# Half as many transfers for the input and output of masked attention, each over 128 partitions

## The chip, the core and the metric

The kernel runs on one core of a Trainium2 chip. The core has a matrix engine (PE, with its weight loads shown as PEld), a vector engine (DVE), a scalar engine (ACT), GpSimd (POOL) and a sync engine (SP). SP only issues transfers here. The core has 16 DMA engines. The metric is the device time of one execution, in microseconds; lower is better.

## The reference, cut to what matters

Eight batches of 256 tokens with 512 features pass four sublayers. The change lies in the first one, grouped-query attention with a mask:

```python
x = x + _L0_xattn_ref(_layernorm(x, axis=-1), ctx_2048, mask_SxS2_bc0, mask_BxS2_bk0, ...)
x = x + _L0_ffn_ref(_layernorm(x, axis=-1), ...)
x = x + _L1_xattn_ref(_layernorm(x, axis=-1), ctx_2048, ctx_2048, L1_xattn_gamma)
x = x + _L1_ffn_ref(_layernorm(x, axis=-1), ...)
return x
```

Within the first line, 32 heads in 8 groups attend over 256 keys, and the result goes through an output projection with a bias `bo`.

## The kernel before

The kernel is written engine by engine: each engine has its own program, and semaphores order them. Four stages run one after another and hand their tokens over in DRAM (`x` to `x1`, `x2`, `x3`, `out`): `build_masked_attention` (0 to 614 us), the ternary feed-forward, the second attention, the gated feed-forward.

Masked attention works on one batch of 256 tokens at a time. A token's place in a tile follows from its number: token 4i + 2t + j lies in partition 64j + i of half t (t and j are 0 or 1). Three kinds of transfer move tokens of this stage, all on SP's queue:

- `a_xz` (line 175): the batch's `x` for the layer norm, loaded two batches ahead, once PE has transposed the previous contents. DVE takes its statistics (L461), POOL turns them into scale and shift (L276 to L281), ACT normalises (L333), PE transposes (L679).
- `a_xr` (line 244): the same `x` again, for the residual sum. It is loaded once the previous batch's `a_xr` has been stored. POOL adds `bo` to it (L315), DVE adds the projection (L538).
- the store of `a_xr` to `x1` (line 251), after L538.

SP's order in its loop over batches b is: load `a_xz` and the context of batch b+2; wait until all stores of batch b-1 have landed; load `a_xr` of batch b; `shift(b+1)` (the row maxima go through DRAM scratch, L211 and L213); `stack(b+2)` (keys and queries go through DRAM scratch, L186 to L205, and come back spread over partitions as `a_ks` and `a_qs`); store `a_xr` of batch b.

POOL's order in its loop is what matters beside it. For batch b it waits for the context of b+2 and splits it (L269, L271), waits for `a_xr` of b and adds `bo` (L315), computes the scales of b+2, and only then makes the first of four spread reciprocals of batch b (L289), which PE turns in group 3 of the batch's 8 head groups (L668):

```python
for b in range(BATCH):
    if b + 2 < BATCH:
        inputs(b + 2)
    pool.wait_ge(s["c_loaded"], 5 * DMA)
    pool.wait_ge(s["xr_loaded"], (b + 1) * QJ * DMA)
    for t in range(ST):
        g.tensor_tensor(xr[:, t, :], xr[:, t, :], keep["bo"][:], ALU.add)...
    if b + 2 < BATCH:
        scales(b + 2)
    for c in range(DC):
        spread(b, c)
```

DVE takes the statistics of batch b+2 in group 1 of batch b, ahead of the row maxima of groups 2 to 7 (L542). PE waits in group 2 for the stacked queries of the next batch (L755).

ACT has a queue of its own for transfers. On it come 32 loads of 768 KB of the ternary weights (`a_tern_stage`), four in each batch.

Of the kernel before, what the change touches and what calls it, by code (L numbers as in the profile page):

```python
# [14 lines left out]
BATCH, SEQ, D = 8, 256, 512  # L15
TOKENS = BATCH * SEQ
DC = D // P
ST = SEQ // P
# [11 lines left out]
DMA = 16  # L30
# [3 lines left out]
QJ = 4  # L34
QI = SEQ // QJ
# [7 lines left out]
def need(engine, semaphore, value):  # L43

    if isinstance(value, int) and value <= 0:
        return
    engine.wait_ge(semaphore, value)
# [22 lines left out]
def build_masked_attention(nc, io, keep, x_in, x_out):  # L70

    PARTS = (("wq", D), ("wk", KV), ("wv", KV), ("wo", D))
    ORDER = ("wk", "wv", "wq", "wo")
    W = sum(DC * n for _, n in PARTS)
    MU = 2 * GROUPS

# [7 lines left out]
    with ExitStack() as ctx:  # L84
        sb = lambda name, shape, dt: ctx.enter_context(nc.sbuf_tensor(name, shape, dt))
        ones_row = sb("ones_row", [P, P], BF16)
        xz = sb("a_xz", [P, ST, D], F32)
        xr = sb("a_xr", [P, ST, D], F32)
# [50 lines left out]
        s = {n: ctx.enter_context(nc.semaphore("a_" + n)) for n in names}  # L139
# [18 lines left out]
            at = PIECES * 3 * b + sum(THIRDS[:g])  # L158
            return [divmod(k, 3) for k in range(at, at + THIRDS[g])]

        def rows(dram, b, j):

            return dram[b * SEQ:(b + 1) * SEQ, :].rearrange("(i j) d -> j i d", j=QJ)[j]

        def place(tile, j):

            half = j % (QJ // ST)
            return tile[half * QI:(half + 1) * QI, j // (QJ // ST), :]

        @block.sync  # L170
        def _(sp):
            def inputs(n):
                need(sp, s["zt_done"], n)
                for j in range(QJ):
                    sp.dma_start(place(xz, j), rows(x_in, n, j)).then_inc(s["xz_loaded"], DMA)
                need(sp, s["ctx_split"], 2 * n)
                sp.dma_start(cf[:], io["ctx_t"][:, n * SEQ:(n + 1) * SEQ].rearrange("(c p) t -> p c t", p=P))\
                    .then_inc(s["ctx_loaded"], DMA)
# [29 lines left out]
            def shift(m):  # L208
                sp.wait_ge(s["mt_copied"], m + 1)
                need(sp, s["shift_loaded"], m * DMA)  # L210
                sp.dma_start(io["m_scr"], m_t[:]).then_inc(s["mt_out"], DMA)  # L211
                sp.wait_ge(s["mt_out"], (m + 1) * DMA)
                sp.dma_start(qs[m % 2][R_SHIFT:R_SHIFT + 2].rearrange("a h t -> a (h t)"),  # L213
                             io["m_scr"].rearrange("(a n) t -> a (n t)", a=2)).then_inc(s["shift_loaded"], DMA)

            inputs(0)
            for name in ORDER[:2]:
                sp.dma_start(stage[:, cols[name]].rearrange("p (c n) -> p c n", c=DC),
# [20 lines left out]
            for b in range(BATCH):  # L239
                if b + 2 < BATCH:  # L240
                    inputs(b + 2)
                need(sp, s["stored"], b * QJ * DMA)
                for j in range(QJ):
                    sp.dma_start(place(xr, j), rows(x_in, b, j)).then_inc(s["xr_loaded"], DMA)
                if b + 1 < BATCH:
                    shift(b + 1)
                if b + 2 < BATCH:
                    stack(b + 2)
                for j in range(QJ):
                    sp.wait_ge(s["x_updated"], ST * b + j // (QJ // ST) + 1)  # L250
                    sp.dma_start(rows(x_out, b, j), place(xr, j)).then_inc(s["stored"], DMA)
            sp.wait_ge(s["stored"], BATCH * QJ * DMA)

        @block.gpsimd
        def _(pool):
            g = nc.gpsimd
            g.memset(keep["ident_bf"][:], 0.0).then_inc(s["ident"], 1)
            g.memset(keep["ident"][:], 0.0).then_inc(s["ident"], 1)
            pool.wait_ge(s["ident"], 2)
            for m in (keep["ident_bf"], keep["ident"]):  # L260
                g.affine_select(out=m[:], in_=m[:], compare_op=ALU.not_equal, fill=1.0, base=0,
                                pattern=[[-1, P]], channel_multiplier=1).then_inc(s["ident"], 1)
            g.memset(keep["half"][:], -0.5).then_inc(s["ident"], 1)
            pool.wait_ge(s["ident"], 5)

            def inputs(n):
                pool.wait_ge(s["ctx_loaded"], (n + 1) * DMA)
                need(pool, s["kv_proj"], n)
                g.tensor_copy(c_hi[:], cf[:]).then_inc(s["ctx_split"], 1)  # L269
                pool.wait_ge(s["ctx_split"], 2 * n + 1)  # L270
                g.tensor_tensor(c_lo[:], cf[:], c_hi[:], ALU.subtract).then_inc(s["ctx_split"], 1)  # L271

            def scales(n):
                pool.wait_ge(s["stats_done"], 2 * ST * (n + 1))
                need(pool, s["z_ready"], ST * n)
                g.tensor_scalar(ve[:], mv[:, :, 1], LN_EPS, None, ALU.add).then_inc(s["rstd_done"], 1)  # L276
                pool.wait_ge(s["rstd_done"], 2 * n + 1)
                g.tensor_tensor(rstd[:], ve[:], keep["half"][:, 0:ST], ALU.pow).then_inc(s["rstd_done"], 1)
                pool.wait_ge(s["rstd_done"], 2 * n + 2)
                for t in range(ST):  # L280
                    g.tensor_scalar(nmr[:, t:t + 1], mv[:, t, 0:1], rstd[:, t:t + 1], -1.0, ALU.mult, ALU.mult)\  # L281
                        .then_inc(s["shift_done"], 1)

            def spread(b, c):

                k = DC * b + c
                pool.wait_ge(s["recip_done"], k + 1)
                need(pool, s["recip_turned"], k)
                g.tensor_copy(rb[:].rearrange("p t (n d) -> p (t n) d", d=HD),  # L289
                              r16[:].rearrange("p t (n o) -> p (t n) o", o=1).broadcast_to([P, ST * GROUPS, HD]))\  # L290
                    .then_inc(s["recip_spread"], 1)

            scales(0)
            inputs(0)
            for i in range(2):
                g.memset(v1[i][:], 0.0).then_inc(s["ident"], 1)
                g.memset(one[:, i, i * HD:(i + 1) * HD], 1.0).then_inc(s["ident"], 1)
                g.memset(one[:, i, (1 - i) * HD:(2 - i) * HD], 0.0).then_inc(s["ident"], 1)
            scales(1)
            inputs(1)  # L300
            g.memset(keep["ones"][:], 1.0).then_inc(s["ident"], 1)
            g.memset(keep["round"][:], ROUND).then_inc(s["ident"], 1)

            pool.wait_ge(s["constants"], 7)
            g.tensor_copy(ks[1][0:QI], ks[0][0:QI]).then_inc(s["same1"], 1)
            g.tensor_copy(qs[1][0:QI], qs[0][0:QI]).then_inc(s["same1"], 1)
            pool.wait_ge(s["ident"], 13)
            pool.wait_ge(s["same1"], 2)
            for b in range(BATCH):
                if b + 2 < BATCH:  # L310
                    inputs(b + 2)
                pool.wait_ge(s["c_loaded"], 5 * DMA)
                pool.wait_ge(s["xr_loaded"], (b + 1) * QJ * DMA)
                for t in range(ST):
                    g.tensor_tensor(xr[:, t, :], xr[:, t, :], keep["bo"][:], ALU.add).then_inc(s["bo_added"], 1)  # L315
                if b + 2 < BATCH:
# [4 lines that stand above are left out]
        @block.scalar  # L321
        def _(act):
# [4 lines left out]

            def normalise(n):
                act.wait_ge(s["shift_done"], ST * (n + 1))
                act.wait_ge(s["xz_loaded"], (n + 1) * QJ * DMA)  # L330
                need(act, s["zt_done"], n)
                for t in range(ST):
                    act.activation(xz[:, t, :], xz[:, t, :], ACT.Identity, scale=rstd[:, t:t + 1], bias=nmr[:, t:t + 1])\  # L333
                        .then_inc(s["z_ready"], 1)
# [95 lines left out]
            split_weight(0)  # L430
            split_weight(1)
            normalise(0)
            split_weight(2)
            load_piece(0)
# [18 lines left out]
        def _(dve):  # L453
            v = nc.vector

            def inputs(n):
                dve.wait_ge(s["xz_loaded"], (n + 1) * QJ * DMA)
                need(dve, s["shift_done"], ST * n)
                need(dve, s["z_ready"], ST * n)
                for t in range(ST):  # L460
                    v.bn_stats(bn[:, t, :], xz[:, t, :]).then_inc(s["stats_done"], 1)  # L461
                for t in range(ST):
                    dve.wait_ge(s["stats_done"], 2 * ST * n + ST + t)
                    v.bn_aggr(mv[:, t, :], bn[:, t, :]).then_inc(s["stats_done"], 1)
# [36 lines left out]
            def project(n, b):  # L501
# [27 lines left out]
                if n == 0:  # L529
                    inputs(1)  # L530
                    constants()
# [1434 lines left out]
```

## Time and profile before

| | |
|---|---|
| median of 3 runs | 1773.48 us (1772.72 to 1776.37) |
| the profiled execution's own time | 1772.72 us |
| its span, first to last instruction | 1770.9 us |
| PE busy | 1451.6 us, 82% |
| DVE, ACT, POOL busy | 46%, 41%, 23% |
| `a_xz` loads | 32 of 128 KB, issue to landing 2.8 to 11.0 us, median 7.7 |
| `a_xr` loads | 32 of 128 KB, 2.8 to 6.5 us, median 3.5 |
| `a_xr` stores | 32 of 128 KB, 2.2 to 11.3 us, median 9.2 |

Busy time is that of instructions; PE's is modelled at its ends. The DMA share of a stretch is the mean busy share of the core's 16 DMA engines in it: 1.00 is all 16, and the value can come out somewhat above. PEclk is the clock granted to PE as a part of full speed (1.00 is 2.4 GHz, 0.50 is 1.2 GHz). A name on SP's queue in a timeline is the issue of a transfer, and its length is the time of issue alone.

### The profile page before, as it was taken

The page shows a single profiled execution, that of the slowest core. Times are in us where ns is not written, and L with a number is a line of the kernel's source. Part 1 is how long each engine was busy: PE and PEld are TensorE (multiplying, and loading weights), DVE is VectorE, ACT ScalarE, POOL GpSimd, SP SyncE. Part 2 cuts the span into 40 slices and gives each one's busy share as a digit, 9 for nine tenths or more (in the row PEclk, how much of TensorE's full clock was granted, in tenths as well). Part 3 has the DMA queues.
Part 4 walks back from the last instruction along what each step waited for, and adds up shares of the span by engine and source line. Part 5 has one row for each costly group of instructions (what it writes and reads, how often), then busy time and mean ns, then how long its engine had stood idle before and what let it go on. Part 6 is the DMA issues. An engine that isn't in the chain of part 4 may idle for free. (4 is left out here: it accounts for less than half of the span.)

```text
span 1770.9 us, 24058 instructions
## 1 busy us (share of the span) xinstructions
PE 1451.6 (82%) x9284; PEld 691.2 (39%) x9362; DVE 807.7 (46%) x1286; ACT 719.1 (41%) x1324; POOL 414.1 (23%) x511
## 2 busy tenths in 40 slices
PE   4586867867776658888728999996799999999998
PEld 3253534534443224444401222221344444444443
DVE  6552543553734267776436666661362231321220
ACT  2154544454454347777514566554442121120120
POOL 7111010110200056766341233201452000000000
PEclk8598978989898869999957999998799999999999
DMA  5626346255252220100054354321441200200100
GB/s 138 134 78 133 84 125 125 68 134 113 79 114 77 70 74 25 37 24 19 25 172 115 109 138 138 103 73 58 157 119 48 72 0 1 71 0 0 48 0 24
DMA packets 86540, 138.17 MB, mean 78 GB/s; under 512 B 8584, under 2 KB 45000, under 8 KB 85904
## 3 DMA queue, kind: packets, MB, share of 16 engines
q1 hardware_dynamic: 73632, 111.54, 23.3%
q10 hardware_dynamic: 12800, 25.17, 5.1%
q8 instruction: 70, 1.15, 0.3%
q14 instruction: 38, 0.31, 0.1%
HBM read 105.85 MB, written 30.83 MB: 77 GB/s over the span
## 5 line engine op out<-in xcount | busy, mean ns | idle before, releaser
L1507 DVE TENSOR_REDUCE c_negmax<-c_psA 128x1 f32<-128x512 f32 x256 | 165.6, 682 | 100.0 <-PE c_psA L1571 98.5
L1872 PE MATMUL d_psGU<-d_zt_lo,d_w_hi 128*128 128x512 bf16 x501 | 191.4, 382 | 4.8 <-POOL d_w_lo L1755 4.3
L1872 PE MATMUL d_psGU<-d_zt_hi,d_w_hi 128*128 128x512 bf16 x502 | 191.6, 382 | 3.0 <-ACT d_silu L1792 2.4
L1872 PE MATMUL d_psGU<-d_zt_hi,d_w_lo 128*128 128x512 bf16 x501 | 191.2, 382 | 0.6
L542 DVE TENSOR_REDUCE a_negmax<-a_psX 128x4 f32<-128x1024 f32 x128 | 149.1, 1216 | 84.4 <-PE a_psX L755 84.4
L1454 ACT ACTIVATE c_probs<-c_psB 128x512 f32<-128x512 f32 x256 | 140.2, 595 | 108.9 <-PE c_psB L1584 108.9
L410 ACT ACTIVATE a_probs<-a_psB 128x512 f32<-128x512 f32 x256 | 138.6, 597 | 104.1 <-PE a_psB L767 104.0
L1792 ACT ACTIVATE d_silu<-d_psGU 128x512 f32<-128x512 f32 x64 | 38.2, 596 | 350.2 <-PE d_psGU L1872 350.2
L1836 DVE TENSOR_TENSOR d_h<-d_psGU,d_silu 128x512 f32<-128x512 f32 x64 | 44.2, 691 | 226.0 <-PE d_psGU L1872 225.8
L755 PE MATMUL a_psX<-a_ks,a_qs 113*128 113x256 bf16 x512 | 82.0, 302 | 79.4 <-DMA a_qs<-q_scr 48.1
L1571 PE MATMUL c_psA<-c_ks,c_qs 96*128 96x512 bf16 x256 | 104.8, 412 | 42.4 <-DMA c_qs<-q_scr 28.8
L767 PE MATMUL a_psB<-a_qs,a_ks 115*128 115x256 bf16 x512 | 91.2, 296 | 23.9 <-ACT a_probs L410 12.2
L1584 PE MATMUL c_psB<-c_qs,c_ks 98*128 98x512 bf16 x256 | 95.0, 389 | 1.8 <-ACT c_probs L1454 0.6
L1884 PE MATMUL d_psD<-d_w_hi,d_h_lo 128*128 128x512 bf16 x252 | 95.5, 379 | 0.3
L1884 PE MATMUL d_psD<-d_w_hi,d_h_hi 128*128 128x512 bf16 x251 | 95.1, 379 | 0.4
L1884 PE MATMUL d_psD<-d_w_lo,d_h_hi 128*128 128x512 bf16 x249 | 94.4, 379 | 0.2
L973 POOL TENSOR_TENSOR b_u<-b_h,b_g 128x512 f32<-128x512 f32 x64 | 86.4, 1362 | 30.2 <-DVE b_h L1104 27.4
L1196 PE MATMUL b_psD<-ternary,b_hq_t 128*128 128x512 bf16 x246 | 64.7, 380 | 32.1 <-DVE b_hq_t L1095 16.9
L755 PEld LDWEIGHTS a_psX<-a_ks,a_qs 113*128 113x128 bf16 x512 | 48.8, 105 | 107.9 <-DMA a_qs<-q_scr 49.8
L1848 DVE TENSOR_TENSOR d_xr<-d_psD,d_xr 128x512 f32<-128x512 f32 x16 | 10.4, 690 | 150.0 <-PE d_psD L1884 112.6
L779 PE MATMUL a_psOS<-a_probs,a_v 128*32 128x256 f32 x1024 | 78.7, 431 | 0.0
L1872 PEld LDWEIGHTS d_psGU<-d_zt_hi,d_w_hi 128*128 128x128 bf16 x512 | 50.4, 98 | 68.3 <-issue 6.0
(219 smaller groups left out, 2596.5 us busy)
## 6 DMA issues: line engine op xcount, KB each, us to landing
a_tern_stage<-in_w ACTq DMA_DIRECT2D x32, 768.0 KB, 4.8
d_weight_stage<-in_w_last SPq DMA_DIRECT2D x24, 512.0 KB, 4.0
a_ks<-k_scr SPq DMA_DIRECT2D x24, 256.0 KB
a_qs<-q_scr SPq DMA_DIRECT2D x24, 256.0 KB
c_ks<-k_scr SPq DMA_DIRECT2D x48, 128.0 KB, 2.6
c_qs<-q_scr SPq DMA_DIRECT2D x48, 128.0 KB, 3.0
a_xz<-in_x SPq DMA_DIRECT2D x32, 128.0 KB, 7.7
a_ctx<-in_ctx_t SPq DMA_DIRECT2D x8, 512.0 KB, 9.0
```

The source lines that it names most:

```text
L410: act.activation(pr[:, e % 4, :, jj * P:(jj + 1) * P].rearrange("p r (a i) -> p a r i", a=2), B[:, u % 2, :].rearrange("p (a r i) -> p a r ...
L542: v.tensor_reduce(negm[:, u, :], X[:, 2 * (u % 2):2 * (u % 2) + 2, :].rearrange("p a (j k) -> p (a j) k", k=SEQ), AX.X, ALU.max, negate=Tr ...
L755: last = pe.matmul(X[:, 2 * (u % 2) + j // 2, (j % 2) * SEQ:(j % 2 + 1) * SEQ], qflat[par][0:K_MAX, 2 * u * SEQ + j * P:2 * u * SEQ + (j + ...
L767: last = pe.matmul(B[:, u % 2, a * SEQ:(a + 1) * SEQ], ks[par][0:K_ALL, j, grp, kt * P:(kt + 1) * P], queries[:, :, j, :], start=True, sto ...
L779: pe.matmul(OS[32 * r:32 * r + 32, c % 2, 0, :], v1[par][:, kt, grp, :], pr[:, (2 * grp + kt) % 4, r, :], start=(grp % 2 == 0 and kt == 0) ...
L973: g.tensor_tensor(u3[:, t % 2, n, :], h[:, n, :], g3[:, n * 512:(n + 1) * 512], ALU.mult)\
L1454: act.activation(pr[:, e % 2, j, :], B[:, j % 2, :], ACT.Exp, scale=HD1 ** -0.5)\
L1507: v.tensor_reduce(negm[:, u:u + 1], A[:, u % 2, :], AX.X, ALU.max, negate=True)\
L1571: pe.matmul(A[:, u % 2, :], qs[par][0:K1, head, (u % QT) * P:(u % QT + 1) * P], ks[par][0:K1, head, :], start=True, stop=True).then_inc(s[ ...
L1584: pe.matmul(B[:, j % 2, :], ks[par][0:K1 + 2, head, kt * P:(kt + 1) * P], qs[par][0:K1 + 2, head, :], start=True, stop=True).then_inc(s["s ...
L1872: last = pe.matmul(GU[:, 2 * up + i % 2, :], wgu[wh][:, i, up, k, :], zt[zh][:, k, :], start=(k == 0 and j == 0), stop=(k == DC - 1 and j ...
L1884: last = pe.matmul(DN[:, t, :], ht[hh][:, i, t * P:(t + 1) * P], wd[wh][:, i, :], start=(i == 0 and j == 0), stop=(i == FC - 1 and j == 2))
```

## The change

The three kinds of transfer are made of two transfers in place of four, one for each half t of the tile. On the side of SBUF each covers all 128 partitions in place of 64. On the side of DRAM the 128 rows are given as a list of two levels in place of one: two (j), and in each of them 64 rows (i) that stand four tokens apart. The same bytes go to the same places, in rows of 2 KB as before. The counts that other engines wait for are halved to fit.

```diff
-        def rows(dram, b, j):
-            return dram[b * SEQ:(b + 1) * SEQ, :].rearrange("(i j) d -> j i d", j=QJ)[j]
-        def place(tile, j):
-            half = j % (QJ // ST)
-            return tile[half * QI:(half + 1) * QI, j // (QJ // ST), :]
+        def rows(dram, b, t):
+            return dram[b * SEQ:(b + 1) * SEQ, :].rearrange("(i t j) d -> t j i d", t=ST, j=QJ // ST)[t]
...
-                for j in range(QJ):
-                    sp.dma_start(place(xz, j), rows(x_in, n, j)).then_inc(s["xz_loaded"], DMA)
+                for t in range(ST):
+                    sp.dma_start(xz[:, t, :], rows(x_in, n, t)).then_inc(s["xz_loaded"], DMA)
...
-                need(sp, s["stored"], b * QJ * DMA)
-                for j in range(QJ):
-                    sp.dma_start(place(xr, j), rows(x_in, b, j)).then_inc(s["xr_loaded"], DMA)
+                need(sp, s["stored"], b * ST * DMA)
+                for t in range(ST):
+                    sp.dma_start(xr[:, t, :], rows(x_in, b, t)).then_inc(s["xr_loaded"], DMA)
...
-                for j in range(QJ):
-                    sp.wait_ge(s["x_updated"], ST * b + j // (QJ // ST) + 1)
-                    sp.dma_start(rows(x_out, b, j), place(xr, j)).then_inc(s["stored"], DMA)
-            sp.wait_ge(s["stored"], BATCH * QJ * DMA)
+                for t in range(ST):
+                    sp.wait_ge(s["x_updated"], ST * b + t + 1)
+                    sp.dma_start(rows(x_out, b, t), xr[:, t, :]).then_inc(s["stored"], DMA)
+            sp.wait_ge(s["stored"], BATCH * ST * DMA)
...
-                pool.wait_ge(s["xr_loaded"], (b + 1) * QJ * DMA)
+                pool.wait_ge(s["xr_loaded"], (b + 1) * ST * DMA)
...
-                act.wait_ge(s["xz_loaded"], (n + 1) * QJ * DMA)
+                act.wait_ge(s["xz_loaded"], (n + 1) * ST * DMA)
...
-                dve.wait_ge(s["xz_loaded"], (n + 1) * QJ * DMA)
+                dve.wait_ge(s["xz_loaded"], (n + 1) * ST * DMA)
```

Three shapes of other transfers, which the change leaves alone, serve as comparison. The stores of keys and queries to scratch (L186, L188, L192) read 128 partitions of SBUF and write a DRAM list whose outermost level has 8 entries. The load of the shift rows (L213) fills 2 partitions from a DRAM list whose outermost level has 2 entries, 16 KB each. The ternary weights go to 128 partitions from a DRAM list whose outermost level has 128 entries.

## Rows read from the trace of the kernel before

**Rows 1.** The page: the span.

```profile
span 1770.9 us, 24058 instructions
```

**Rows 2.** Busy time by stretch, columns PE to POOL, PEclk, DMA share, GB/s.

```profile
201.00:273.00 72.00, 52.93 (x525) 32.50 (x524) 29.89 (x48) 32.52 (x73) 8.59 (x12) 0.86 0.47 106
...
1234.00:1770.90 536.90, 507.87 (x2320) 234.52 (x2368) 141.43 (x208) 104.77 (x169) 57.60 (x32) 0.97 0.15 47
```

**Rows 3.** PE's waits in stage one: us in total, times, longest.

```profile
PE a_psX L755 <- DMA a_qs<-q_scr: 48.1, 6, 8.6
...
PE a_psOS L668 <- POOL a_recip_rows L289: 24.7, 8, 5.3
```

**Rows 4.** Timeline of SP's queue, batch 2: start, length of issue, what.

```profile
216.84 1.25 SPq L205 DMA_DIRECT2D a_qs<-q_scr  x3
218.13 2.41 SPq L251 DMA_DIRECT2D x<-a_xr  x4
220.59 2.51 SPq L175 DMA_DIRECT2D a_xz<-in_x  x4
223.15 0.59 SPq L177 DMA_DIRECT2D a_ctx<-in_ctx_t  x1
231.23 2.38 SPq L244 DMA_DIRECT2D a_xr<-in_x  x4
```

**Rows 5.** Timeline of PE, batch 2; in brackets the wait before.

```profile
229.57 1.89 PE L755 MATMUL a_psX<-a_ks,a_qs 113*128 113x256 bf16 x8 [8.64 <-DMA a_qs<-q_scr]
...
243.63 0.69 PE L668 MATMUL a_psOS<-ident,a_recip_rows 128*128 128x128 f32 x2 [5.29 <-POOL a_recip_rows L289]
```

**Rows 6.** Timeline of POOL, batch 2.

```profile
235.83 1.04 POOL L269 CAST a_ctx_hi<-a_ctx 128x1024 bf16<-128x1024 f32 x1 [36.84 <-DMA a_ctx<-in_ctx_t]
...
239.05 2.48 POOL L315 TENSOR_TENSOR a_xr<-a_xr,bo 128x512 f32<-128x512 f32 x2
```

**Rows 7.** Timeline of SP's queue ahead of batch 0.

```profile
26.23 0.69 SPq L186 DMA_DIRECT2D k_scr<-a_k_hi  x1
...
79.99 0.23 SPq L213 DMA_DIRECT2D a_qs<-m_scr  x1
80.27 2.47 SPq L175 DMA_DIRECT2D a_xz<-in_x  x4
```

**Rows 8.** DMA share and rate of short stretches, columns as in rows 2.

```profile
2.50:3.50 1.00, 0.00 (x0) 0.00 (x0) 1.00 (x2) 0.00 (x0) 1.00 (x2) 1.00 0.59 201
...
27.50:28.50 1.00, 1.00 (x11) 0.90 (x10) 1.00 (x1) 0.00 (x0) 1.00 (x1) 1.00 0.42 115
...
46.50:47.50 1.00, 1.00 (x11) 0.90 (x10) 0.00 (x0) 0.00 (x0) 1.00 (x1) 1.00 0.42 146
...
80.50:81.50 1.00, 0.00 (x0) 0.00 (x0) 0.00 (x0) 0.00 (x0) 0.00 (x0) 0.50 0.13 33
...
94.00:95.00 1.00, 1.00 (x17) 0.54 (x10) 0.00 (x0) 0.00 (x0) 0.91 (x2) 1.00 1.06 414
...
228.00:230.00 2.00, 0.43 (x3) 0.31 (x4) 0.00 (x0) 0.00 (x0) 0.00 (x0) 0.50 1.05 367
```

**Rows 9.** Timeline of POOL in batches 0 and 7.

```profile
98.21 0.40 POOL L289 COPY a_recip_rows<-a_sums_recip 128x256 f32<-128x256 f32 x1 [1.74 <-DVE a_sums_recip L476]
...
573.17 2.50 POOL L315 TENSOR_TENSOR a_xr<-a_xr,bo 128x512 f32<-128x512 f32 x2 [25.72 <-DMA a_xr<-in_x]
```

**Rows 10.** Timeline of SP's queue, the stores of batches 6 and 7.

```profile
558.89 4.05 SPq L251 DMA_DIRECT2D x<-a_xr  x4
...
607.80 3.61 SPq L251 DMA_DIRECT2D x<-a_xr  x4
613.60 0.84 SPq L889 DMA_DIRECT2D b_x<-x  x2
```

**Rows 11.** Timeline of DVE: the first two arrivals of a_xz.

```profile
6.76 1.29 DVE L461 BATCH_NORM_STATS2 a_bn<-a_xz 128x6 f32<-128x512 f32 x2 [1.14 <-DMA a_xz<-in_x]
...
24.82 1.29 DVE L461 BATCH_NORM_STATS2 a_bn<-a_xz 128x6 f32<-128x512 f32 x2 [0.15 <-DMA a_xz<-in_x]
```

## The prediction

> **What bounds the kernel now.** I read the page of the profile first: a span of 1770.9 us [rows 1]; the profiled execution took 1772.72 us in all, 1.8 us more, and the median of the three runs is 1773.48. All sums below are made against the span and carry over to the median with +2.6. The busy time by stretch comes next. In the last stage PE works 507.9 of 536.9 us, while in a batch of the first stage it works 52.9 of 72.0 [rows 2]. The change touches only the first stage, where PE is idle for a quarter of the time, so the view that decides is PE's waits there. Two of them hang on transfers. The queries' way back from scratch costs it 48.1 us over 6 batches, and POOL's spread reciprocals (L289) cost 24.7 us, 8 times [rows 3]. The second looks like a wait for POOL alone. In POOL's timeline one sees that it isn't: POOL waits for the context until 235.83, splits it, starts on `a_xr` at 239.05, and only then makes the scales and the reciprocals that PE takes up at 243.63 after an idle time of 5.29 us [rows 5, 6]. So from POOL's start on `a_xr` to PE there are 4.6 us of fixed work, and no slack: whatever delays the landing of `a_xr` beyond 239 delays PE by as much. The load of `a_xr` itself stands behind three others on SP's queue: stacked queries at 216.84, the stores at 218.13, `a_xz` at 220.59, the context at 223.15, and, after a wait for the stores to land, `a_xr` at 231.23 [rows 4].
>
> **What the change removes.** Per batch six issues of SP (two of each kind), at 2.4 to 2.6 us for four [rows 4], 0.6 us each, so 1.2 us per kind. DVE, ACT, POOL and PE keep all their instructions, and their waits have the same meaning. The rows moved stay 2 KB long and the bytes stay the same.
>
> **What it adds: fewer DMA engines per transfer.** The shape of a transfer seems to set how many of the 16 engines carry it. Three transfers of before show this. The load of the shift rows (outermost level of 2) is issued at 79.99, and the next issue is 80.27 [rows 7]. In the stretch 80.5 to 81.5 the engines move 33 GB/s, which in 1 us is just its 2 rows of 16 KB, at a DMA share of 0.13, which is 2 of 16 [rows 8]. The stores of the new keys (128 partitions on the SBUF side, outermost level of 8 on the DRAM side) begin at 26.23 [rows 7], and while they run the share is 0.42, though nothing hinders them. Two stores of queries, of the same two sides, that were queued one behind the other run at 0.42 as well, 146 GB/s [rows 8]: at most 8 of 16, with the second not on the other 8. The weight loads (128 on both sides) reach 1.06 and 414 GB/s [rows 8]. The smaller outermost level of the two sides fits all three. After the change it is 2 on the DRAM side, so I take it that each of these transfers runs on two engines, and both halves on the same two. The Trainium skill states the same rule (DMA: Bandwidth & Descriptors, section "Why a DMA increments its semaphore by 16 and not by 1"): the engine count is the largest number up to 16 that divides the slowest dimension of both sides, and the lowest-numbered engines are used. By that rule it is 2 here; the trace agrees, with 0.13 and 0.42.
>
> **What 512 KB cost on two engines.** Each engine carries 256 KB. Rates per engine: 414 / (1.06 x 16) = 24.4 GB/s for the weight loads, 201 / (0.59 x 16) = 21.3 for the first `a_xz` loads, 33 / (0.13 x 16) = 16 for the shift rows [rows 8]. The weight loads have rows of 2 KB and a queue that never runs dry, which is what two busy engines will look like, so I go by these: 262,144 B / 24.4 = 10.7 us, rounded to 11 for the gaps. The ends are 10.7 and 16. Before, four transfers cost about their issue time, 2.5 us. By the Trainium skill's figure of some 27 GiB/s for one engine (DMA: Bandwidth & Descriptors, Specifications) an estimate would be 9.0 us each, and the sum a fifth smaller, 160 us.
>
> **Batches 1 to 5, worked out on batch 2.** The stacked queries occupy the engines until about 227: from 228 on the rate is 367 GB/s, as 2 KB rows move [rows 8], and PE takes up the queries at 229.57 [rows 5]. On the two engines the stores then run 227 to 238 and land at 239.5 (1.5 us more, the time from the shift load's issue to its end at 81.5 [rows 7, 8]). `a_xz`, queued behind, runs 238 to 249. The context has 32 KB per engine, 1.4 us, to 250.4. `a_xr` can be issued at 239.5 but runs 250.4 to 261.4 and lands at 263. POOL's 4.6 us follow: PE goes on at 267.6 instead of 243.6, +24.0. One of ACT's weight loads falls into these 36 us and shares the two engines: 48 KB per engine, 2 us, of which I count one. That makes 25 per batch after taking off 1 us for the issues saved, **5 x 25 = 125 us**. PE has nothing else to do meanwhile, since L668 stands ahead of its other work in order. DVE's statistics move from 233.6 to about 250 and the row maxima behind them too, but both end ahead of 267.
>
> **The other places.** Batch 0 has no stores ahead. `a_xz` is issued at 80.27 [rows 7]; its data flow from 82 to 93, context to 94.4, `a_xr` to 105.4, landed 107, with the weight load 109, POOL's reciprocals 113.5 in place of 98.21 [rows 9]: **+15**. Batch 6 has no `a_xz` and no context: stores +8.5, `a_xr` +8.5, weight load +2: **+19**. Batch 7: the stores start at 558.89 and their four issues last 4.05 us [rows 10], because the second half is added up later; data 560.4 to 571.4, landed 573, `a_xr` landed at 587 in place of 573.17 [rows 9], where POOL was waiting: **+14**. Last store: 607.80, data 609.3 to 620.3, landed 622, in place of the next stage's first load at 613.60 [rows 10]: **+8**. Start: the first `a_xz`, issued at 0.7, lands at 14 rather than before 6.76, +7.5. The second lands 11 + 2.5 after its issue in place of 24.82 - 19 = 6, so +7.5 [rows 11]. Both are followed by the chain DVE, POOL, ACT, PE, so together **+15**.
>
> The sum: 125 + 15 + 19 + 14 + 8 + 15 = 196. Span 1967, median 1773.5 + 196 = **1970 us**, 11% more. With 10.7 in place of 11 and no weight loads it is some 20 less, and a slack of 3 to 5 us per batch that I don't see would take another 30: 1920. With 12.3 us per 512 KB (the 21.3 GB/s) each batch gains 4 us: 2000.
>
> **Rivals.**
>
> All 16 engines carry each transfer, as they do for 64 rows. Then only issues are saved. For it speaks that 128 partitions of SBUF do go over all 16 in the weight loads; against it the stores of keys. The context would be issued 2.5 us earlier and POOL idles until it arrives; the engines are full there, though (share 1.05 at 228 to 230 [rows 8]), so 0 to 2.5 us of each batch come back. Five batches, and 1.2 us each at the start (twice), in batches 0, 6 and 7 and at the end, give 0 to 20 us: 1754 to 1773, most likely 1766. It decides from the point where the DMA share with only these transfers in flight is above a half. The Trainium skill (DMA: Bandwidth & Descriptors, "Rules for kernel authors") advises just what the change does, one transfer over 128 partitions in place of two over disjoint halves; by that advice alone the time would be the 1766 of this rival.
>
> Two engines, but another pair for each half t. Then 512 KB cost 5.5 us. Batch 2: stores to 232.5, `a_xz` to 238, context 239.4, `a_xr` 245, landed 246.5, PE at 251: +7.5, with a weight load 9. Five of them 45, the other places about 25: 1843. Against it stand the two stores of queries at 0.42.
>
> The two engines run at the shift rows' 16 GB/s. Then it is 16 us per 512 KB, and each batch of 1 to 5 gains 15 more, the rest about 45: 1970 + 120 = 2090. Against it: those rows lie in one partition and are 16 KB long.
>
> That the change doesn't do what it says is out: the counts show in the list of transfers at once.
>
> **How the numbers follow.** Forecast 0.83, all 16 engines 0.08, other pairs 0.04, 16 GB/s 0.05. The range 1900 to 2020 holds the forecast's own spread (0.80 of its 0.83); the rivals lie outside. About 0.2%, 3.5 us, is what a measurement here can tell from no change. Of the 16-engine case half is faster by more than that: faster 0.05, same 0.03, slower 0.92.
>
> **What would show it.** Per batch in the list of transfers: `a_xz`, `a_xr` and stores 2 each, 256 KB, with `a_xz` and `a_xr` landing after 10 to 30 us. A DMA share near 0.13 and about 50 GB/s for some 30 us in each of batches 1 to 5. PE's waits: L668 for POOL from 24.7 to about 170 us, and L755 for the queries unchanged near 48. POOL's wait moves from the context to `a_xr`. Batch periods near 97 us in place of 72; stages two to four unchanged in length. I am wrong if the DMA share stays high there, if the landing is near 5 us, or if the wait is there but the batch ends no later.

## The result, and the profile after

The changed kernel takes 1967.79 us, median of 4 runs (1965.95 to 1969.84), beside 1773.1 us of the kernel before: 1.110 times as long, 95% interval 1.107 to 1.113. The forecast was 1970 us. The span grew from 1770.9 to 1964.4 us, by 193.5.

The page of the changed kernel, with its span, its main queue, its chain and two kinds of transfer:

```profile
span 1964.4 us, 24010 instructions
...
q1 hardware_dynamic: 72192, 111.54, 20.3%
...
PE 23%; another core or an unknown queue 2%; DVE 1%; DMA 0%; POOL 0%; issue 0%; ACT 0%; DVEq 0%
...
a_xz<-in_x SPq DMA_DIRECT2D x16, 256.0 KB
```

The bytes of the main queue are 111.54 MB as before. For `a_xz` there are 16 transfers of 256 KB in place of 32 of 128 KB.

Busy time by stretch, columns as in [rows 2]: the start, two of the long batches, batches 6 and 7, and the three later stages.

```profile
0.00:95.00 95.00, 38.78 (x252) 25.87 (x252) 51.70 (x61) 15.88 (x22) 40.00 (x31) 0.77 0.49 111
...
253.00:349.00 96.00, 52.01 (x521) 32.45 (x521) 29.71 (x49) 32.60 (x74) 8.61 (x12) 0.79 0.34 80
...
636.00:720.00 84.00, 51.55 (x507) 30.84 (x507) 32.33 (x56) 30.10 (x59) 4.16 (x6) 0.84 0.35 78
720.00:807.00 87.00, 45.87 (x384) 20.70 (x386) 12.48 (x31) 28.38 (x55) 4.23 (x6) 0.78 0.15 47
807.00:1193.00 386.00, 290.48 (x1465) 135.45 (x1487) 242.68 (x361) 211.95 (x371) 199.18 (x303) 0.89 0.21 67
1193.00:1427.00 234.00, 217.93 (x1346) 60.19 (x1345) 136.59 (x248) 133.43 (x240) 56.12 (x61) 0.99 0.32 97
1427.00:1964.40 537.40, 508.22 (x2320) 234.53 (x2368) 141.42 (x208) 104.76 (x169) 57.72 (x32) 0.97 0.15 47
```

A middle batch takes 96 us in place of 72, with PE busy for 52.0 of it beside 52.9 before: the work is the same, the idle time is not. Over the whole stage PE's 4154 instructions are busy for 449.6 us in place of 435.2, at a mean granted clock of 0.79 in place of 0.88; these 14.4 us of slower work are small beside the 193.7, and most of the growth is idle time. The later stages keep their lengths (386 and 234 us, and 537.4 beside 536.9). The first stage ends at 807.3 in place of 613.6, 193.7 us later, which is all of the growth.

PE's waits in the first stage, columns as in [rows 3]; L750 was L755 before and L663 was L668:

```profile
PE a_psX L750 <- DVE a_negmax L537: 117.2, 40, 19.9
PE a_psOS L663 <- POOL a_recip_rows L284: 89.5, 10, 18.9
PE a_psX L750 <- DMA a_qs<-q_scr: 48.2, 6, 9.8
PE a_psX L674 <- ACT a_xz L328: 38.4, 2, 24.7
```

Two of these waits before, over the whole execution (after the change the whole execution shows the same 38.4 for the second):

```profile
PE a_psX L755 <- DVE a_negmax L542: 30.6, 41, 1.6
...
PE a_psX L679 <- ACT a_xz L333: 23.5, 2, 17.0
```

The wait for the stacked queries stands still (48.2 beside 48.1 in [rows 3]). The one for POOL's reciprocals grew from 24.7 to 89.5, and another, which came in pieces of at most 1.6 us before, is longer than that: PE waits 117.2 us for DVE's row maxima, 30.6 before. The wait for ACT's normalised `a_xz` at the start grew by 14.9 us.

Batch 2 again. SP's queue, to be read against [rows 4]:

```profile
270.56 1.46 SPq L200 DMA_DIRECT2D a_qs<-q_scr  x3
272.06 1.33 SPq L246 DMA_DIRECT2D x<-a_xr  x2
273.43 15.06 SPq L170 DMA_DIRECT2D a_xz<-in_x  x2
288.54 7.43 SPq L172 DMA_DIRECT2D a_ctx<-in_ctx_t  x1
296.01 6.62 SPq L239 DMA_DIRECT2D a_xr<-in_x  x2
```

Then PE, against [rows 5], POOL, against [rows 6], and DVE in the same batch:

```profile
284.24 1.89 PE L750 MATMUL a_psX<-a_ks,a_qs 113*128 113x256 bf16 x8 [9.76 <-DMA a_qs<-q_scr]
...
307.67 2.17 PE L750 MATMUL a_psX<-a_ks,a_qs 113*128 113x256 bf16 x8 [17.85 <-DVE a_negmax L537]
321.27 0.69 PE L663 MATMUL a_psOS<-ident,a_recip_rows 128*128 128x128 f32 x2 [11.44 <-POOL a_recip_rows L284]
```

```profile
306.09 1.04 POOL L264 CAST a_ctx_hi<-a_ctx 128x1024 bf16<-128x1024 f32 x1 [53.55 <-DMA a_ctx<-in_ctx_t]
...
316.70 2.48 POOL L310 TENSOR_TENSOR a_xr<-a_xr,bo 128x512 f32<-128x512 f32 x2 [7.36 <-DMA a_xr<-in_x]
...
320.82 0.40 POOL L284 COPY a_recip_rows<-a_sums_recip 128x256 f32<-128x256 f32 x1
```

```profile
304.78 1.29 DVE L456 BATCH_NORM_STATS2 a_bn<-a_xz 128x6 f32<-128x512 f32 x2 [37.65 <-DMA a_xz<-in_x]
```

Count from the issue of the stacked queries (216.84 before, 270.56 after). PE takes them up after 12.7 us before and 13.7 after. POOL has the context after 19.0 and 35.5, starts on `a_xr` after 22.2 and 46.1, and PE goes on with the reciprocals after 26.8 and 50.7: 23.9 us later.

The DMA share in that batch, columns as in [rows 8]:

```profile
284.00:286.00 2.00, 1.76 (x9) 1.33 (x10) 0.00 (x0) 1.96 (x5) 0.00 (x0) 0.50 0.13 51
...
292.00:294.00 2.00, 0.00 (x0) 0.00 (x0) 0.00 (x0) 0.00 (x0) 0.00 (x0) 1.00 1.01 308
...
302.00:304.00 2.00, 0.00 (x0) 0.00 (x0) 0.00 (x0) 0.00 (x0) 0.00 (x0) 0.50 0.13 49
...
312.00:314.00 2.00, 0.00 (x0) 0.00 (x0) 0.00 (x0) 0.00 (x0) 0.00 (x0) 0.50 0.13 50
...
316.00:318.00 2.00, 0.00 (x0) 0.00 (x0) 0.00 (x0) 0.00 (x0) 1.30 (x2) 0.50 0.00 1
```

0.13 of 16 engines is two, and they move about 50 GB/s, some 25 per engine. In between, at 292, all 16 are busy (1.01), just after ACT issued a weight load at 289.86. At 316 the two fall silent, and POOL starts on `a_xr` at 316.70.

### The profile page after: what moved, and what is told of

Same layout as the page of the kernel before. It is cut to its first block and busy times, and to the rows that moved or that the text cites. A ratio compares the mean times of both kernels' runs of the same rounds, so it can differ in the third digit from the quotient of the medians.

```text
span 1964.4 us, 24010 instructions
## 1 busy us (share of the span) xinstructions
PE 1466.2 (75%) x9284; PEld 694.4 (35%) x9362; DVE 807.3 (41%) x1286; ACT 719.9 (37%) x1324; POOL 413.5 (21%) x511
## 3 DMA queue, kind: packets, MB, share of 16 engines
q1 hardware_dynamic: 72192, 111.54, 20.3%
## 5 line engine op out<-in xcount | busy, mean ns | idle before, releaser
L750 PE MATMUL a_psX<-a_ks,a_qs 113*128 113x256 bf16 x512 | 86.7, 314 | 166.6 <-DVE a_negmax L537 117.2
L750 PEld LDWEIGHTS a_psX<-a_ks,a_qs 113*128 113x128 bf16 x512 | 49.8, 108 | 198.3 <-DVE a_negmax L537 136.6
L456 DVE BATCH_NORM_STATS2 a_bn<-a_xz 128x6 f32<-128x512 f32 x16 | 10.3, 685 | 207.5 <-DMA a_xz<-in_x 207.5
L968 POOL TENSOR_TENSOR b_u<-b_h,b_g 128x512 f32<-128x512 f32 x64 | 86.4, 1362 | 30.6 <-DVE b_h L1099 27.7
L663 PE MATMUL a_psOS<-ident,a_recip_rows 128*128 128x128 f32 x64 | 14.9, 320 | 89.5 <-POOL a_recip_rows L284 89.5
```

What stands on the lines that cost most here:

```text
L750: last = pe.matmul(X[:, 2 * (u % 2) + j // 2, (j % 2) * SEQ:(j % 2 + 1) * SEQ], qflat[par][0:K_MAX, 2 * u * SEQ + j * P:2 * u * SEQ + (j + ...
L968: g.tensor_tensor(u3[:, t % 2, n, :], h[:, n, :], g3[:, n * 512:(n + 1) * 512], ALU.mult)\
```

## The experiments

The theory is that a transfer runs on as many engines as the smaller outermost level of its two sides allows, and that all three kinds of transfer of this stage lie on one chain. The rivals are that fewer, larger transfers are to blame, that any two-level list is slow, and that part of the three kinds is hidden. Each median below stands beside runs of the kernel before on the same chip.

In `contig128`, `outer4`, `outer8`, `outer64`, `contig_four`, `four_outer2` and `single_4k` tokens sit in other places of the tile, the same in load and store. The mask's rows keep the old order of queries in `outer4`, `outer8`, `outer64` and `four_outer2`; in this problem all its rows are equal, so the output does not depend on it.

**contig128.** The transfers of the changed kernel, with a DRAM side of one level:

```diff
-            return dram[b * SEQ:(b + 1) * SEQ, :].rearrange("(i t j) d -> t j i d", t=ST, j=QJ // ST)[t]
+            return dram[b * SEQ + t * P:b * SEQ + (t + 1) * P, :]
...
-            sp.dma_start(mask_u8, io["mask_qk"].rearrange("(i j) k -> i j k", j=QJ)).then_inc(s["masks_in"], DMA)
+            sp.dma_start(mask_u8, io["mask_qk"].rearrange("(j i) k -> i j k", j=QJ)).then_inc(s["masks_in"], DMA)
```

> Two transfers of 128 partitions and 256 KB as in the changed kernel, but half t now holds tokens 128t to 128t+127, so that the DRAM side is one list of 128 rows. If the two-level list is the cause, through the number of engines: all 16 engines carry each transfer and the time is back at that of before or a little below, 1755 to 1776 us, the wait of PE for the spread reciprocals back near 25 us. If it is that transfers are fewer, larger, or over 128 partitions: it stays near 1968 us.

Measured: 1758.32 us beside 1773.22; ratio 0.991, interval 0.988 to 0.994. So two transfers of 128 partitions are not the trouble. They come with a gain of 15 us once all engines carry them. PE's wait for the spread reciprocals is 17.0 us, 24.7 before.

**outer4 and outer8.** One number in the list of the changed kernel:

```diff
-... .rearrange("(i t j) d -> t j i d", t=ST, j=QJ // ST)[t]
+... .rearrange("(i t j) d -> t j i d", t=ST, j=4)[t]
```

and `j=8` in the second.

> As the changed kernel, but the outermost DRAM level has 4 entries of 32 rows. Two-level list and engine count: 4 engines, 512 KB in about 5.5 us in place of 11, time about 1843 us (1825 to 1865). If any two-level list costs the same, or if the number and size of transfers decide: near 1968 us.

> Outermost DRAM level of 8 entries of 16 rows. Engine count: 8 engines, 512 KB in 2.7 us, which is about the issue time of the four transfers of before, so 1770 to 1790 us. If any two-level list costs the same: near 1968 us.

Measured: 1844.98 us beside 1773.22 for 4 (ratio 1.040, 1.037 to 1.044), and 1781.11 for 8 (1.004, 1.002 to 1.006). Outermost 2, 4 and 8 thus cost 194.7, 71.8 and 7.9 us more than before. The time follows the outermost level, with the number and size of the transfers alike. In `outer4`, in a stretch in which only these rows move, the DMA share is 0.26, four engines, at 101 GB/s, 25 each:

```profile
254.00:256.00 2.00, 2.00 (x27) 0.92 (x20) 0.00 (x0) 0.00 (x0) 0.00 (x0) 0.71 0.26 101
```

**four_outer2.** The kernel before, its transfers neither fewer nor larger, each with a list of 2 times 32 rows:

```diff
-            return dram[b * SEQ:(b + 1) * SEQ, :].rearrange("(i j) d -> j i d", j=QJ)[j]
+            return dram[b * SEQ:(b + 1) * SEQ, :].rearrange("(i j e) d -> j e i d", j=QJ, e=2)[j]
```

> The kernel before with its four transfers of 64 partitions per tile, but each with a DRAM list of 2 times 32 rows. Engine count by the outermost level: 2 engines again, so 1955 to 1985 us although no transfer is larger or fewer than before. If fewer and larger transfers are the cause: near 1773 us.

Measured: 1970.55 us beside 1773.22 (ratio 1.111, 1.107 to 1.115), as the changed kernel. With contig128 it settles the matter: the number and size of transfers aren't needed for the loss, the outermost level is. Its page lists 32 transfers of `a_xz`, and a stretch of batch 2 shows the same two engines at work for both halves:

```profile
a_xz<-in_x SPq DMA_DIRECT2D x32, 128.0 KB
```

```profile
286.00:288.00 2.00, 2.00 (x12) 1.47 (x10) 0.00 (x0) 1.30 (x4) 0.00 (x0) 0.50 0.13 51
304.00:306.00 2.00, 0.00 (x0) 0.00 (x0) 0.00 (x0) 0.00 (x0) 0.00 (x0) 0.50 0.13 51
```

**only_xz, only_xr, only_store.** The kernel before with one kind changed, here `a_xz`, and the counts waited for halved for that kind; `rows2` has the body of the changed `rows`:

```diff
-                for j in range(QJ):
-                    sp.dma_start(place(xz, j), rows(x_in, n, j)).then_inc(s["xz_loaded"], DMA)
+                for t in range(ST):
+                    sp.dma_start(xz[:, t, :], rows2(x_in, n, t)).then_inc(s["xz_loaded"], DMA)
```

> Only the loads of a_xz are changed; a_xr and the stores keep their four transfers. If each kind costs its own 8.5 us on one chain of transfers: batches 1 to 5 gain 8 to 10 us each, batch 0 8, the start 15, about 65 in all: 1838 us (1820 to 1855). If a_xz is hidden, being loaded two batches ahead: only the start's 15 us, 1788.

> Only the loads of a_xr are changed. One chain: GpSimd's split of the context covers some 3 us of the later landing, so 6 us in each of batches 1 to 5, 7 to 9 in batches 0, 6 and 7: about 53, 1826 us (1805 to 1845). If a_xr were hidden behind the loads ahead of it: 1773.

> Only the stores are changed. One chain: they hold back a_xz and the context on the two engines and the issue of a_xr, 6.5 us in each of batches 1 to 5, 8 in batches 6 and 7, 8 at the end of the stage: about 56, 1829 us (1810 to 1850). If stores are off the path except the last: 1781.

Measured beside 1774.0: 1842.99 (ratio 1.038, 1.036 to 1.040), 1836.49 (1.035, 1.033 to 1.036) and 1837.72 (1.036, 1.033 to 1.038), or +69.0, +62.5 and +63.7. Together that is 195.2, and the whole change costs 194.7. The three add up, so none is hidden behind another. The estimates of 65, 53 and 56 were each low, by 4 to 10 us. From the issue of the queries to POOL's reciprocals, batches 1 to 5 grew by 8.5 us each both in `only_xr`, where 6 were expected, and in `only_store`, where 6.5 were. PE's waits show where each comes in. In `only_xz` (L759 and L672 are L755 and L668 of before, L683 is the transpose of `a_xz`):

```profile
PE a_psX L759 <- DVE a_negmax L546: 75.8, 40, 12.3
...
PE a_psX L683 <- ACT a_xz L337: 38.4, 2, 24.3
...
PE a_psOS L672 <- POOL a_recip_rows L293: 21.1, 8, 5.4
```

and in `only_xr`:

```profile
PE a_psOS L672 <- POOL a_recip_rows L293: 74.2, 9, 13.5
...
PE a_psX L759 <- DVE a_negmax L546: 29.7, 37, 2.9
```

and in `only_store`:

```profile
PE a_psX L759 <- DVE a_negmax L546: 63.9, 40, 9.2
...
PE a_psOS L672 <- POOL a_recip_rows L293: 42.0, 9, 9.7
```

A late `a_xz` reaches PE by way of DVE's row maxima (75.8) and, at the start, of ACT (38.4 beside 23.5 before), with POOL's reciprocals at 21.1, no more than before. A late `a_xr` reaches it by way of POOL (74.2), while the wait for the row maxima stays at 29.7 and the one for ACT, over the whole execution, at 23.6. Late stores reach it both ways, since `a_xz` and `a_xr` both come behind them.

**single_4k.** One transfer of 512 KB per tile, 4 KB in one piece for each partition:

```diff
-            return dram[b * SEQ:(b + 1) * SEQ, :].rearrange("(i t j) d -> t j i d", t=ST, j=QJ // ST)[t]
+            return dram[b * SEQ:(b + 1) * SEQ, :].rearrange("(p t) d -> p t d", t=ST)
...
-                for t in range(ST):
-                    sp.wait_ge(s["x_updated"], ST * b + t + 1)
-                    sp.dma_start(rows(x_out, b, t), xr[:, t, :]).then_inc(s["stored"], DMA)
+                sp.wait_ge(s["x_updated"], ST * (b + 1))
+                sp.dma_start(rows(x_out, b), xr[:]).then_inc(s["stored"], DMA)
```

The loads are changed alike, and the mask is loaded in four pieces, in the new order of queries.

> One transfer of 512 KB per tile: token 2p + t lies in partition p, so a partition's two rows are 4 KB in one piece, and all 16 engines carry it. If the gain of contig128 over before came from fewer issues and completions: 1750 to 1758 us. If the later store (it waits for both halves) and the later start of each tile's first bytes weigh as much: 1758 to 1765.

Measured: 1760.54 us beside 1774.0 (ratio 0.992, 0.991 to 0.993). That is no better than contig128, whose interval overlaps it, and lies in the second of the two ranges expected. The second halving brings nothing more on the whole. Whether fewer issues still gain something, and the later store takes it back, this run does not tell apart.

**contig_four and outer64.** Where contig128's 15 us come from. The first has four transfers of 64 neighbouring rows, with the mask loaded in the new order; the second has two transfers with the levels turned inside out:

```diff
-            return dram[b * SEQ:(b + 1) * SEQ, :].rearrange("(i j) d -> j i d", j=QJ)[j]
+            return dram[b * SEQ:(b + 1) * SEQ, :].rearrange("(j i) d -> j i d", j=QJ)[j]
```

```diff
-... .rearrange("(i t j) d -> t j i d", t=ST, j=QJ // ST)[t]
+... .rearrange("(i t j) d -> t i j d", t=ST, j=QJ // ST)[t]
```

> The kernel before with its four transfers of 64 partitions per tile, but each from 64 neighbouring rows of DRAM, as contig128 has 128. All 16 engines in each theory. If contig128 gained over before by half as many issues: this one is back at 1770 to 1776 us. If it gained by the rows lying side by side: 1755 to 1763.

> Two transfers per tile and the changed kernel's two-level DRAM list turned inside out: 64 entries of 2 neighbouring rows, into partition 2i + j. The smaller outermost level is 64, so all 16 engines: if the number of issues gave contig128 its gain, 1754 to 1765 us; if a two-level list has a cost of its own whatever its outermost level, 1775 us or more.

Measured: 1774.29 us beside 1774.4 for contig_four (ratio 1.000, 0.999 to 1.002), no change, and 1762.45 for outer64 (0.993, 0.991 to 0.995). Neighbouring rows alone bring nothing. Half as many transfers bring about 12 to 15 us when all engines carry them. The place of that gain can be seen in batch 2 of contig128, in SP's queue and then POOL's:

```profile
213.24 1.44 SPq L200 DMA_DIRECT2D a_qs<-q_scr  x3
...
216.77 0.45 SPq L172 DMA_DIRECT2D a_ctx<-in_ctx_t  x1
225.75 0.81 SPq L239 DMA_DIRECT2D a_xr<-in_x  x2
```

```profile
228.33 1.04 POOL L264 CAST a_ctx_hi<-a_ctx 128x1024 bf16<-128x1024 f32 x1 [33.03 <-DMA a_ctx<-in_ctx_t]
...
235.67 0.40 POOL L284 COPY a_recip_rows<-a_sums_recip 128x256 f32<-128x256 f32 x1
```

The same reciprocals before:

```profile
243.18 0.40 POOL L289 COPY a_recip_rows<-a_sums_recip 128x256 f32<-128x256 f32 x1
```

From the issue of the stacked queries to the context's arrival it is 15.1 us in place of 19.0 [rows 4, 6], and the reciprocals start after 22.4 in place of 26.3. The context is issued 3.5 us after the queries in place of 6.3 [rows 4].

## Why the prediction was right, and the step that wasn't

**Two engines for each transfer: right.** The reading of three unchanged transfers (0.13 and twice 0.42 [rows 8]) gave the number of engines, and the profile after shows 0.13 for both halves one after the other. Had the halves used different pairs, the share would have been 0.25 and the time near 1843, as four engines gave it in outer4. The rule of the Trainium skill (DMA: Bandwidth & Descriptors, section "Why a DMA increments its semaphore by 16 and not by 1") gives the same number of engines, 2 and 4. The traces agree, with shares of 0.13 and 0.26, and at 64 and 128 there was no loss. The advice of the Trainium skill (DMA: Bandwidth & Descriptors, "Rules for kernel authors") to use one 128-partition transfer for two over halves goes with a gain in contig128 and outer64, by 0.9 and 0.7%. In the changed kernel, with an outermost level of 2, the same merging lost 11.0%.

**The price per 512 KB: right.** I took 11 us from 24.4 GB/s per engine. The two engines move about 51 GB/s while they are alone, 25.5 each, which makes 10.3, and in batch 2 `a_xr` comes 10.6 us after the context. The estimate of 9.0 us beside it, from a figure of the Trainium skill (DMA: Bandwidth & Descriptors, Specifications), was too low. Its sum was also misreckoned: 2 us less on each of 24 times 512 KB make about 148, not 160.

**The chain within a batch: right in its ends.** Forecast from the issue of the queries: context 34.6 (landed at 250.4 plus about a microsecond), `a_xr` 46.2, PE 50.8. Measured: 35.5, 46.1 and 50.7. That they agree to 0.1 us is in part luck: the 50.8 leave out the weight load issued at 289.86, and each 512 KB were forecast 0.4 to 0.7 us too long. The step from there to 25 us a batch does not add up as written, since 24.0, one more for the weight load and one less for the issues are 24. Measured are 24.5 on average.

**The sum by place**, from the same two timelines, issue to issue or to POOL's reciprocals:

| place | forecast | measured |
|---|---|---|
| start, to the first `a_xz` load of batch 0's loop (80.27, 95.33) | 15 | 15.1 |
| batch 0 (17.9, 31.8) | 15 | 13.9 |
| batches 1 to 5 | 125 | 122.4 (25.9, 23.9, 24.3, 23.9, 24.4) |
| batch 6 (20.1, 37.3) | 19 | 17.2 |
| batch 7 (16.7, 33.9) | 14 | 17.2 |
| last store to the next stage's load (5.8, 13.5) | 8 | 7.7 |
| sum | 196 | 193.5 |

The table leaves 0.2 us for the rest of the stage. Batch 7 was 3 us short. I left ACT's weight load out of it, which I had counted in the others. One is issued at 752.14, while `a_xr` (issued at 745.72) is under way, and by the prediction's reckoning its share on two engines is 2 us; the rest is not accounted for.

**What was wrong: where PE would wait.** I wrote that the wait for the spread reciprocals would grow from 24.7 to about 170 us, because L668 stands ahead of PE's other work. It doesn't. In group 3 two units of row scores (L755) stand ahead of it and need DVE's maxima of the units before, and DVE takes those only after the statistics of `a_xz`. So in batch 2 PE first waits 17.85 us for DVE, runs two units at 307.67, and then waits 11.44 us for POOL. Over the stage the wait for DVE is 117.2 us (30.6 before), and the one for POOL is 89.5 where about 170 was forecast. I had moved DVE's statistics to 250 (34.2 us after the queries' issue, where 33.2 was forecast) and seen that they end ahead of POOL, so in batch 2 the time was not touched. PE's order in groups 2 and 3 would have told the two waits apart. POOL's wait did not move from the context to `a_xr` as written, either: it grew at both, 305.4 us for the context (214.2 before) and 142.0 for `a_xr` (61.6 before).

**Additive pieces.** The prediction added store, `a_xz`, context and `a_xr` end to end. The three single edits bear that out (195.2 beside 194.7). Two orders make the chain. Rows on the same two engines wait for earlier ones, so a late store delays both loads. And DVE takes the statistics of `a_xz` ahead of the row maxima of the batch at hand, so `a_xz`, loaded two batches ahead, is not hidden: in `only_xz` POOL's reciprocals cost PE no more than before, and the row maxima 75.8 us.

## What to carry to other kernels

Before merging transfers, look at the outermost level of both sides' lists, not at the number of partitions: here 2, 4 and 8 entries cost 11.0%, 4.0% and 0.4%, while 64 or 128 gained 0.7 and 0.9% over four transfers. If the layout asks for a small outer level, turn the levels inside out or move the tokens to other partitions, as outer64 and contig128 do. The DMA share of a short stretch in which only that transfer moves tells how many engines it has, and that is to be had from neighbouring transfers before the change is made.

## What the runs showed of the hardware that I had not expected

SP itself is held up at the issue while earlier rows are still to be moved by two engines. The issue of two `a_xz` loads took 15.06 us in batch 2 (2.51 for four before [rows 4]), and that of the context, which uses all engines, 7.43 (0.59 before [rows 4]). Over the kernel single issues of `a_xz` took up to 10.0 us, 1.7 before. In batch 2 of outer4, with four engines, the two together took 5.96. That the engines' queues were full is the likely reason, and no run shows it. SP had nothing urgent behind them here. Whether the time would be any shorter without this hold-up was not tried; that the chain forecast without it ends within 0.1 us of the measured one in batch 2 speaks against much of it, with the luck in that agreement named above.
